# FFN weight pieces moved from a score stage to a PV stage in a one-core perceiver block

### Which function is being tuned?

```python
def _quant_per_tensor(x):
    scale = jnp.maximum(jnp.max(jnp.abs(x)), MIN_RANGE) / QP
    return (_ste_round(x / scale), scale)
...
scores = jnp.einsum('bqhd,bkhd->bhqk', q * SCALE, k)
attn = jax.nn.softmax(scores, axis=-1)
out = jnp.einsum('bhqk,bkhd->bqhd', attn, v).reshape(B, SQ, INNER)
...
wq, sw = _quant_per_tensor(w)
out = jnp.matmul(xq, wq.T) + b[None, :]
```

### What does the change do?

The 8 pieces of a turn go to the PV stage of the second half, PV(b,1); the last 8 go to PV(7,0), where they stood after it, in PV(7,1). On VectorE piece i stands behind the low part of tile i + 1. On the sync queue all eight loads of a turn stand together, behind the first three tiles' loads of the next score stage. The stores move from GpSimd's queue to the sync queue (pieces 0 to 5) and ScalarE's (6 and 7). The wait that keeps VectorE until the turn's stores have landed moves to the end of the PV stage. Apart from that, the last PV stage, PV(7,1), waits before each of its four output banks for that bank's copy of the stage before, not for all four at once.

```diff
--- before.py
+++ after.py
@@ -632,6 +632,18 @@
             sp.wait_ge(s_aq_lo, QP * (b + 1))
         sp.dma_start(aq_raw[:, i % 2, :], w_rows[w][chunk, :, cols * D:(cols + 1) * D]).then_inc(s_wp[i % 2], 16)
 
+    def store_w(eng, b, i):
+        w, chunk, cols = w_piece(b - 4, i)
+        dst = (dram["w2q"] if w else dram["w1q"])[chunk, :, cols * D:(cols + 1) * D]
+        if i >= W - 2:
+            eng.wait_ge(s_wdone, W * b + i + 1)
+        eng.dma_start(dst, M["w_out"][:, i % 2, :]).then_inc(s_wst[i % 2], 16)
+
+    def sp_w(sp, b, w, last=False):
+        for i in range(W):
+            load_w(sp, b, i, b if w == "max" else b - 4, last)
+            if w == "quantise" and i >= 2:
+                store_w(sp, b, i - 2)
     def v_w_max(dve, b, i):
         w, chunk, cols = w_piece(b, i)
         dve.wait_ge(s_wp[i % 2], 16 * (W // 2 * b + i // 2 + 1))
@@ -661,12 +673,6 @@
     def v_w_stored(dve, b):
         for i in range(2):
             dve.wait_ge(s_wst[i], 16 * (W // 2) * (b - 3))
-
-    def g_w_store(pool, b, i):
-        w, chunk, cols = w_piece(b - 4, i)
-        pool.wait_ge(s_wdone, W * b + i + 1)
-        dst = dram["w2q"] if w else dram["w1q"]
-        pool.dma_start(dst[chunk, :, cols * D:(cols + 1) * D], M["w_out"][:, i % 2, :]).then_inc(s_wst[i % 2], 16)
 
 
     def t_scores(pe, b, half, k, first=False):
@@ -712,13 +718,15 @@
             ins = pe.transpose(banks[SUM_COLS][:, j * P:(j + 1) * P], rec[:, j * P:(j + 1) * P], ident[:, :])
         ins.then_inc(s_db, 1)
 
-    def t_pv(pe, b, half, k, first=False):
+    def t_pv(pe, b, half, k, first=False, last=False):
         u, r = 2 * b + half, kr(k)
         pe.wait_ge(s_plo, KT * u + k + 1)
         pe.wait_ge(s_nlo, KT * b + k + 1)
-        if k == 0 and not first:
+        if k == 0 and not first and not last:
             pe.wait_ge(s_o, C * u)
         for c in range(C):
+            if k == 0 and last:
+                pe.wait_ge(s_o, C * (u - 1) + c + 1)
             w = slice(c * P, (c + 1) * P)
             ins = split3(pe.matmul, banks[OUT + c][:, :], nat_hi[0:r, k, w], nat_lo[0:r, k, w],
                          p_hi[0:r, k, :], p_lo[0:r, half, k, :], k == 0, k == KT - 1)
@@ -731,7 +739,7 @@
     def pe_pv(pe, b, half, first=False, last=False):
         u = 2 * b + half
         for k in range(KT):
-            t_pv(pe, b, half, k, first)
+            t_pv(pe, b, half, k, first, last)
             if k == 0:
                 if not last:
                     t_max_rows(pe, u + 1)
@@ -745,7 +753,7 @@
         for k in range(KT):
             t_scores(pe, b, half, k)
 
-    def act_pv(act, b, half, first=False, last=False, next_s=True):
+    def act_pv(act, b, half, first=False, last=False, next_s=True, w=None):
         u, v, vh = 2 * b + half, 2 * b + half + 1, 1 - half
         if first:
             for k in range(EARLY, KT):
@@ -771,6 +779,8 @@
                 a_rec(act, u)
             if next_s and KT - 4 <= k < KT - 1:
                 a_ct(act, u + 2, k - KT + 4)
+            if w == "quantise" and W + 1 <= k < W + 3:
+                store_w(act, b, k - 3)
 
     def act_s(act, b, half):
         u = 2 * b + half
@@ -783,7 +793,7 @@
             elif k in (3, 5, 7, 9):
                 a_aq(act, b, C + (k - 3) // 2)
 
-    def dve_pv(dve, b, half, first=False, next_s=True):
+    def dve_pv(dve, b, half, first=False, next_s=True, w=None):
         u, v, vh = 2 * b + half, 2 * b + half + 1, 1 - half
         late = range(EARLY, KT) if first else ()
         for k in late[:3]:
@@ -800,10 +810,16 @@
             if k + 3 < KT:
                 v_sub(dve, v, vh, k + 3)
             v_plo(dve, v, vh, k)
+            if w == "max" and 1 <= k <= W:
+                v_w_max(dve, b, k - 1)
+            if w == "quantise" and 1 <= k <= W:
+                v_w_quantise(dve, b, k - 1)
             if next_s and KT - 4 <= k < KT - 1:
                 v_ct(dve, u + 2, k - KT + 4)
-
-    def dve_s(dve, b, half, first=False, w=None):
+        if w == "quantise":
+            v_w_stored(dve, b)
+
+    def dve_s(dve, b, half, first=False):
         u = 2 * b + half
         for k in range(KT):
             v_max(dve, u, half, k)
@@ -811,13 +827,6 @@
                 v_ct(dve, u, k + 3)
             if k < C:
                 v_out(dve, u - 2, k, first)
-            elif w and k < C + W:
-                if w == "max":
-                    v_w_max(dve, b - 1, k - C)
-                else:
-                    v_w_quantise(dve, b - 1, k - C)
-        if w == "quantise":
-            v_w_stored(dve, b - 1)
 
     def pool_pv(pool, b, half, first=False, next_s=True):
         v, vh = 2 * b + half + 1, 1 - half
@@ -833,20 +842,18 @@
             if aq and k in (1, 3):
                 g_aq(pool, b + 1, 2 + k // 2)
 
-    def pool_s(pool, b, half, w=None):
+    def pool_s(pool, b, half):
         if half:
             for k in range(KT):
                 g_nat(pool, b, k)
                 if k == 3:
                     g_store(pool, b - 1, half)
-                if w == "quantise" and k >= C + 1:
-                    g_w_store(pool, b - 1, k - C - 1)
         else:
             g_store(pool, b - 1, half)
             for i in range(C, QP):
                 g_aq(pool, b, i)
 
-    def sp_pv(sp, b, half, first=False):
+    def sp_pv(sp, b, half, first=False, w=None):
         for k in range(3):
             load_rawt(sp, b + 1, half, k)
         if half == 0:
@@ -855,8 +862,9 @@
         else:
             for k in range(3):
                 load_nat(sp, b + 1, k)
-
-    def sp_s(sp, b, half, w=None):
+            sp_w(sp, b, w)
+
+    def sp_s(sp, b, half):
         if half == 0:
             for i in (C, C + 1):
                 load_aq(sp, b, i)
@@ -871,8 +879,6 @@
                 if k + 2 < KT:
                     load_rawt(sp, b, half, k + 2)
                 load_nat(sp, b, k)
-                if w and 0 <= k - 4 < W:
-                    load_w(sp, b - 1, k - 4, b - 1 if w == "max" else b - 5)
 
     def act_begin(act):
         for k in range(3):
@@ -1005,8 +1011,7 @@
         sp.dma_start(raw_piece[n % RAWS][:, :], sums_dram[n // C, :, n % C, :, :].rearrange("p b n -> p (b n)")).then_inc(s_ld[n % RAWS], 16)
 
     def cross_sp(sp):
-        for i in range(2):
-            load_w(sp, NB - 1, i, 3, last=True)
+        sp_w(sp, NB - 1, "quantise", last=True)
         sp.wait_ge(s_pv, KT * (UNITS - 1))
         sp.dma_start(wv_raw[:, :, :], A["L0_xattn_w_kv"].rearrange("(c p) n -> p c n", p=P)[:, :, INNER:]).then_inc(s_wv, 16)
         sp.wait_ge(s_ct_lo, KT * UNITS)
@@ -1014,8 +1019,6 @@
         sp.dma_start(xr[:, :, :], dram["x"]).then_inc(s_x, 16)
         sp.dma_start(bout[:, :], row_of(A["L0_xattn_b_out"], D)).then_inc(s_gate, 16)
         sp.dma_start(gate[:, 0:1], row_of(A["L0_xattn_gate"], 1)).then_inc(s_gate, 16)
-        for i in range(2, W):
-            load_w(sp, NB - 1, i, 3, last=True)
         sp.wait_ge(s_st, 16 * (UNITS - 1))
         for n in range(N):
             if n == N // 2:
@@ -1162,8 +1165,8 @@
             def turn(b, first=False, w=None):
                 sp_pv(sp, b, 0, first)
                 sp_s(sp, b + 1, 0)
-                sp_pv(sp, b, 1)
-                sp_s(sp, b + 1, 1, w)
+                sp_pv(sp, b, 1, w=w)
+                sp_s(sp, b + 1, 1)
 
             sp_begin(sp)
             turn(0, first=True, w="max")
@@ -1175,17 +1178,19 @@
 
         @block.scalar
         def _(act):
-            def turn(b, first=False):
+            def turn(b, first=False, w=None):
                 act_pv(act, b, 0, first)
                 act_s(act, b + 1, 0)
-                act_pv(act, b, 1)
+                act_pv(act, b, 1, w=w)
                 act_s(act, b + 1, 1)
 
             act_begin(act)
             turn(0, first=True)
-            with act.Fori(1, NB - 1) as b:
+            with act.Fori(1, 4) as b:
                 turn(b)
-            act_pv(act, NB - 1, 0, next_s=False)
+            with act.Fori(4, NB - 1) as b:
+                turn(b, w="quantise")
+            act_pv(act, NB - 1, 0, next_s=False, w="quantise")
             act_pv(act, NB - 1, 1, last=True)
             cross_act_wv(act)
             cross_act(act)
@@ -1195,8 +1200,8 @@
             def turn(b, first=False, w=None):
                 dve_pv(dve, b, 0, first)
                 dve_s(dve, b + 1, 0, first)
-                dve_pv(dve, b, 1)
-                dve_s(dve, b + 1, 1, w=w)
+                dve_pv(dve, b, 1, w=w)
+                dve_s(dve, b + 1, 1)
 
             dve_begin(dve)
             turn(0, first=True, w="max")
@@ -1205,12 +1210,10 @@
             v_w_scales(dve)
             with dve.Fori(4, NB - 1) as b:
                 turn(b, w="quantise")
-            dve_pv(dve, NB - 1, 0, next_s=False)
+            dve_pv(dve, NB - 1, 0, next_s=False, w="quantise")
             for c in range(C):
                 v_out(dve, UNITS - 2, c)
             v_den(dve, UNITS - 1)
-            for i in range(W):
```

(9 more changed lines are left out.)

### Where does the old version spend its time?

The page is one execution under the profiler, slowest core; times in us unless marked ns, Lnnn a source line. Parts: engine busy times, 40 slices in busy tenths (PEclk is TensorE's granted clock), DMA queues, the critical chain, the costliest instruction groups (busy, mean ns, idle before and its releaser), DMA issues. The chain is left out here.

```text
span 1537.7 us, 21022 instructions
## 1 busy us (share of the span) xinstructions
PE 1386.9 (90%) x6300; PEld 1094.4 (71%) x6306; DVE 996.9 (65%) x1373; ACT 716.3 (47%) x1216; POOL 667.1 (43%) x523
## 2 busy tenths in 40 slices
PE   4989899999999999999989998999899988987347
PEld 3667678878887887888778876887688767765233
DVE  5546975566647665755656667666765584685976
ACT  3435654454445444544544444444444441572545
POOL 3412963464437343824463446244634353252520
PEclk9989999999999999999999999999999999998668
DMA  5962323252244315341623163315431534886000
GB/s 186 264 186 90 107 68 110 92 183 76 79 134 145 109 41 166 111 123 34 201 70 117 40 194 103 109 41 174 131 103 47 154 103 151 278 306 155 1 1 28
DMA packets 114510, 184.95 MB, mean 120 GB/s; under 512 B 11512, under 2 KB 44792, under 8 KB 114432
## 3 DMA queue, kind: packets, MB, share of 16 engines
q1 hardware_dynamic: 105856, 160.51, 33.2%
q0 software_dynamic: 8576, 23.60, 5.6%
HBM read 149.99 MB, written 36.70 MB: 121 GB/s over the span
## 5 line engine op out<-in xcount | busy, mean ns | idle before, releaser
L82 PE MATMUL psum<-aq_hi,ct_hi 128*128 128x512 f32 (+1 forms) x832 | 330.1, 397 | 32.7 <-DVE ct_lo L530 32.7
L82 PE MATMUL psum<-p_hi,nat_hi 128*128 128x512 f32 (+1 forms) x832 | 332.7, 400 | 4.0 <-DVE ostage L583 4.0
L84 PE MATMUL psum<-p_hi,nat_lo 128*128 128x512 f32 (+1 forms) x832 | 327.5, 394 | 0.0
L83 PE MATMUL psum<-p_lo,nat_hi 128*128 128x512 f32 (+1 forms) x832 | 327.4, 394 | 0.0
L83 PE MATMUL psum<-aq_lo,ct_hi 128*128 128x512 f32 (+1 forms) x832 | 327.2, 393 | 0.0
L84 PE MATMUL psum<-aq_hi,ct_lo 128*128 128x512 f32 (+1 forms) x832 | 327.0, 393 | 0.0
L598 POOL TENSOR_TENSOR acc<-scores,acc 128x512 f32<-128x512 f32 (+1 forms) x176 | 280.1, 1591 | 52.2 <-ACT scores L500 40.6
L564 DVE TENSOR_TENSOR p_lo<-scores,p_hi 128x512 fp32r<-128x512 f32 (+1 forms) x208 | 192.5, 928 | 153.6 <-ACT p_hi L507 103.9
L545 DVE TENSOR_TENSOR mx<-scores,mx 128x512 f32<-128x512 f32 (+1 forms) x176 | 159.6, 907 | 126.1 <-ACT scores L495 125.7
L495 ACT ACTIVATE scores<-psum 128x512 f32<-128x512 f32 (+1 forms) x208 | 123.8, 595 | 245.0 <-PE psum L84 244.8
L530 DVE TENSOR_TENSOR ct_lo<-rawt,ct_hi 128x512 fp32r<-128x512 f32 (+1 forms) x208 | 170.8, 823 | 91.4 <-ACT ct_hi L487 91.4
(11 more groups left out here) (190 smaller groups left out, 1382.1 us busy)
## 6 DMA issues: line engine op xcount, KB each, us to landing
rawt<-in_ctx_t SPq DMA_DIRECT2D x208, 256.0 KB, 2.9
nat_raw<-in_ctx SPq DMA_DIRECT2D x96, 256.0 KB, 4.0
ctx_sums<-ostage POOLq DMA_DIRECT2D x16, 1024.0 KB, 7.3
aq_raw<-in_L_ffn_w SPq DMA_DIRECT2D x64, 256.0 KB, 3.5
sums_raw<-ctx_sums SPq DMA_DIRECT2D x32, 512.0 KB, 6.9
absorbed_q<-stage SPq DMA_DIRECT2D x32, 448.0 KB, 4.5
aq_raw<-absorbed_q SPq DMA_DIRECT2D x56, 256.0 KB, 3.1
w_quantised<-w_out POOLq DMA_DIRECT2D x32, 128.0 KB, 3.2
```

The lines of the kernel that those rows point to most:

```text
L82: mm(out, wh, xh, start=first, stop=False)
L83: mm(out, wh, xl, start=False, stop=False)
L84: return mm(out, wl, xh, start=False, stop=last)
```

### What were the times without the change?

| what | value |
|---|---|
| time, median of 3 | 1547.1 us (1546.95 to 1549.76) |
| profiled execution | 1539.38 us, span 1537.7 us |
| TensorE matmul busy | 1386.9 us, 90% |
| VectorE busy | 996.9 us, 65% |
| ScalarE / GpSimd busy | 716.3 us, 47% / 667.1 us, 43% |
| mean granted clock of TensorE | 0.958 |
| DMA, mean | 120 GB/s |

### Did it help?

Run time went down by 2.5%.

The changed kernel takes 1512.3 us (median of 4, 1506.67 to 1512.83) against 1548.4 us of the kernel before on the same chip (median of 4, 1546.95 to 1550.67): 36.1 us less, ratio 0.9751, 95% interval 0.9723 to 0.9779.

What follows compares the result with a forecast made beforehand. TensorE was taken to bound the kernel, waiting for VectorE in S(b+1,1). Gains of 28, 10 and 2 us make 40, less 4 charged: net 36 us, so 1511 us, range 1499 to 1530.

Steps and rivals of the forecast that it cites:

- What bounds the stage: In S(b+1,1): TensorE waits for VectorE's ct_lo and, at the next PV's start, last maximum, about 4.4 us per quantise turn.
- That the pieces' loads, VectorE work and stores in that stage are the cause: Score stage S(b+1,1): taking loads, VectorE work and GpSimd's stores out was to remove most of TensorE's waiting there.
- Quantise turns fall to a max turn, 28 us: Loop: three quantise turns of 157.50 us fall to a max turn's 148.20, 3 x 9.3 = 28 us.
- 10 us of idle time elsewhere: All seven turns: most of TensorE's remaining idle time goes, 7 x 1.5, estimated below 2.1, = 10 us.
- The seam at the new place: PV(b,1) into the next score stage: ct_lo just before or behind need; 1 us a turn, 4 us with last stores.
- the prediction's two prices: VectorE in PV(b,1): a tile's own work about 1.9 us, a quantised piece 0.9 to 1.4 us.
- the delay: PV(b,1): with eight pieces after tile 1 at 1176 us, tile 9 comes at roughly 1200 instead of 1195 us.
- a term that the prediction counted in the turns of before: Quantise turns before: 3.1 of the extra 9.3 us are TensorE's matmuls, slower after pauses, granted clock 0.98 against 1.00.
- The case that the prediction feared: New place: scalings of 2.36 us, stretched roundings, eight pieces 30 us, VectorE 15 us late at three seams, 1552 us; slower 0.04.
- Bank-by-bank waiting saves 2 us: Last PV stage: waiting bank by bank saves about half of TensorE's 4.0 us there, 2 us.

### Why the prediction came out right, and which of its steps did not

The prediction was 1511 us, 36 us less than before; measured were 1512.3 us, 36.1 us less. The main cause of the gain is that a weight piece's whole way, its load, VectorE's work on it and its store, no longer stands in the score stage, where the sync queue, VectorE and GpSimd each work in order on the context tiles too. A quantise turn fell from 157.0 and 158.0 us to 148.9 and 147.3 us, and a max turn from 148.2 and 147.4 to 145.5 us, which is a turn without any wait of TensorE.

**What bounds the stage: right.** The prediction said that TensorE waits there for ct_lo, the low part of a context tile, whose tile comes late behind the pieces, and for the last maximum. The three waits of 4.4 us for the maximum are gone, and of the 10.6 us for ct_lo in the quantise turns 4.6 are left, 1.5 us at the start of each of three score stages.

**That the pieces' loads, VectorE work and stores in that stage are the cause: right, but none of them carries it alone.** With the loads cut to 16 KB at the old place the quantise turns lost 3.7 to 4.1 of their 11.5 and 12.5 us (to 152.9 and 154.3); with scaling and rounding replaced by an operation that GpSimd does not hold up, 3.1 to 4.7 us (to 153.9 and 153.2); with the stores alone moved off GpSimd the time was the same (ratio 1.0018, 0.9994 to 1.0042). With only the loads whole, or VectorE's work, or the stores on GpSimd, 5.0 to 9.4 us stayed; with all three out of the stage and scaling and rounding out of the kernel, nothing. So the loss belongs to the waits in order that the three make together: a context tile's load waits in the sync queue behind a piece's load (the queue stood still for 4 us so), that for VectorE's piece two before, and that piece for GpSimd, for its load or for a store to land. A further wait shows only when the others shrink: with the loads alone left, the quantise turns' longest waits of TensorE, 7.1 us in all, are for VectorE standing until the stores have landed. How the loss divides among these waits is argued from the traces, not shown, as every run at the old place kept the stores. In the max turns, where VectorE's reduction is not held up and nothing is stored, the size of the loads made the whole cost: with loads of 16 KB for 256 KB at the old place those turns took 145.5 and 145.9 us.

**Quantise turns fall to a max turn, 28 us, and 10 us of idle time elsewhere: about right.** Measured against two traces of the kernel before (executions of 1539.4 and 1552.3 us), and net of the costs below, the two full quantise turns gave 18.8 and 19.8 us, the last one with the stage behind it 6.1 and 7.8 us, and turns 0 to 3 together 7.8 and 13.4 us.

**The seam at the new place: 8.6 us where 4 were charged.** The prediction took 1.9 us for a tile's own work, 0.9 to 1.4 us for a quantised piece, and 1 us a turn for the seam between PV(b,1) and S(b+1,1), rounded up to 4 us in all. VectorE's timeline of the changed kernel in PV(6,1), tile 2, and then GpSimd's:

```profile
1153.56 0.68 DVE L557 TENSOR_TENSOR scores<-scores,psum 128x512 f32<-128x512 f32 x1
1154.15 0.68 DVE L564 TENSOR_TENSOR p_lo<-scores,p_hi 128x512 fp32r<-128x512 f32 x1
1154.76 0.47 DVE L666 TENSOR_SCALAR aq_raw<-aq_raw,inv 128x512 f32<-128x512 f32 x1
1155.27 1.40 DVE L671 TENSOR_SCALAR w_out<-aq_raw 128x512 bf16<-128x512 f32 x1
1156.59 0.68 DVE L557 TENSOR_TENSOR scores<-scores,psum 128x512 f32<-128x512 f32 x1
```

```profile
1155.06 1.33 POOL L598 TENSOR_TENSOR acc<-scores,acc 128x512 f32<-128x512 f32 x1 [1.70 <-ACT scores L500]
```

Each rounding falls on GpSimd's running sum, which begins 0.2 to 0.3 us ahead of it, and ends 0.3 us after the sum. All 32 of them take 1.28 to 1.41 us, where 0.43 us was the median before. A piece costs 1.9 us and a tile with a piece 3.03 us (from 1153.56 to 1156.59), more than the 2.72 us between two tiles that TensorE's pace set for VectorE before (its low parts of tiles 8 and 9 began at 1192.00 and 1194.72 us), so VectorE falls behind over eight tiles. Those 3.03 us lie inside the 2.8 to 3.3 that the prediction's two prices make, but by luck: the piece was priced too low and the tile's own work too high, as its two operations take 1.2 us here. So the prediction had the delay nearly right: the low part of tile 9 began 25.8 us behind that of tile 1 (1149.57 to 1175.36 us), where it said about 24. TensorE then waits 1.5 us for ct_lo at each of the three seams, 4.6 us in all. The rest is a term that the prediction counted in the turns of before, as slower matmuls behind a wait, and left out here: behind the first and the third of these waits the granted clock was 0.50, the 1.2 GHz level, for 3.4 us; behind the second it stayed at 1.00. The three turns lose 3.4, 1.8 and 3.4 us, 8.6 us together. With scaling and rounding taken out of the changed kernel the seams disappear and the turns take 145.5 us.

The case that the prediction feared, each scaling held up for 2.36 us and each rounding stretched, VectorE 15 us late and 1552 us in all, has the same cause. It came by half: every rounding was stretched, but VectorE and GpSimd fall into step, only the first scaling of a stage (1.5 us) is held up, and TensorE waits 1.5 us.

**Bank-by-bank waiting saves 2 us: wrong in this kernel.** The prediction put half of TensorE's 4.0 us in front of the last PV stage down as won, as each output bank is now waited for by itself. The wait grew from 3.98 to 5.83 us. The last eight pieces now lie in PV(7,0), and VectorE is late with its low parts there. Behind them it stands still once more before it copies the banks:

```profile
1252.85 2.54 DVE L564 TENSOR_TENSOR p_lo<-scores,p_hi 128x512 fp32r<-128x512 f32 x3 [0.61 <-ACT p_hi L507]
1256.58 2.48 DVE L583 TENSOR_TENSOR ostage<-psum,rec 128x512 f32<-128x512 f32 x4 [1.19 <-issue]
```

TensorE's part of PV(7,0) was over at 1251.6 us. The 1.19 us are VectorE's wait for the last pieces' stores, which were issued at 1248.7 and 1251.8 us: the later one landed at 1256.50 us. With scaling and rounding taken out the same wait of TensorE is 2.19 us, so VectorE's work on the pieces in PV(7,0) costs 3.6 us. The 1.8 us that are then saved against 3.98 fit the prediction's 2 for waiting bank by bank, but no run changed that wait alone.

**Two errors that met.** The seams cost 4.6 us more than was charged, and the last PV stage lost 1.9 us where 2 were to be won: about 8 us in all. Against the execution of the first trace, from which the terms were read, the gain is 27.2 us (1539.4 to 1512.2). 36 us came out because they were taken off the median of the kernel before, which lies 7.7 us above that execution. That the two errors are of one size is luck. Read from the second trace, the turns ahead of the quantise turns give 13.4 us and not 7.8, and the stages behind the loop, which the change does not shorten, take 4.7 us more in the kernel before.

By the Trainium skill, "SBUF — State Buffer", section "Who interferes with whom", a VectorE tensor_scalar that runs in a two-port mode and a GpSimd instruction shut each other out of a shared port pair for a whole instruction, a VectorE operation with two SBUF inputs contends with GpSimd's reads, and tensor_reduce on trn2 never contends. The traces here agree: the rounding took 0.43 us alone and 1.28 to 1.41 us beside GpSimd's sums, a reduction of 512 columns 0.67 to 0.69 us throughout.

### What carries over to other kernels?

Work that fills gaps is best placed where its loads, its engine work and its stores all leave the in-order queues of the tiles that the busiest engine waits for; taking one of the three away at the old place gave at most 20 of the 36 us, as other waits took the place of those that were gone. Price such work in its new place by what runs beside it there, not by its median elsewhere: a rounding of 0.43 us became 1.40 us. And take two traces of the kernel before, where its times scatter by half a per cent, before small terms are added up.

### What was not expected of the hardware?

**A VectorE operation's width did not set its time.** A scaling of 128x8 took 0.22 us alone and 1.25 to 2.10 us beside GpSimd's work, where one of 128x512 took 0.47 us alone and 1.52 to 2.36 us beside it. Cutting the columns to 8 moved the time by half a per cent (ratio 0.9953) and left the quantise turns no shorter (158.4 and 159.1 us against 157.0 and 158.0); replacing the operations by a reduction took 3 to 5 us off each of these turns.

**The stage behind the loop runs in two rhythms.** VectorE's timeline of the kernel before, where sums are split into high and low parts behind the loop, three pieces at a time:

```profile
1346.36 3.50 DVE L1090 TENSOR_TENSOR sums_lo<-sums_raw,sums_hi 128x1024 fp32r<-128x1024 f32 x3
...
1364.78 5.70 DVE L1090 TENSOR_TENSOR sums_lo<-sums_raw,sums_hi 128x1024 fp32r<-128x1024 f32 x3
```

The same three operations take 3.50 us where GpSimd's own piece falls on VectorE's PSUM work and 5.70 us where it falls on them. In the first trace of the kernel before three such groups went fast, in the changed kernel's none, and its stretch from the start of the last copies of the PV banks to the first head-output matmul took 57.9 us against 53.4. Nothing of the change is in that stage: a second trace of the unchanged kernel has no fast group either, and also 57.9 us there. Four of the eleven traces made here have fast groups, so whole times hold up to 5 us of this, and turn lengths in the loop do not.
